# High and low parts of the context made on 128 partitions and moved to the stacked keys inside SBUF

**Trace summary.** One profiled execution on the slowest core, in us unless ns is written; L12 is line 12 of the kernel. 1 busy time (PEld: TensorE's weight loads), 2 busy tenths in 40 slices (PEclk: granted clock), 3 DMA queues, 4 the chain that ended last, 5 costly groups with the idle time before them and its releaser, 6 DMA issues.

```text
span 256.1 us, 4323 instructions
## 1 busy us (share of the span) xinstructions
PE 197.2 (77%) x1500; PEld 137.1 (54%) x1506; DVE 172.3 (67%) x371; ACT 146.8 (57%) x236; POOL 104.9 (41%) x201
## 2 busy tenths in 40 slices
PE   4883796899799989987987984948596887742675
PEld 3662694776588868765654562524253544220344
DVE  7243655444747544778858678888899995897751
ACT  7429368589444455343554522338394989725871
POOL 6202021111213222144125315846677577488850
PEclk9998899999999999999999999788687998996557
DMA  6846029326522590015661730642000000000011
GB/s 216 275 112 134 1 55 196 97 111 140 152 71 53 134 296 7 1 47 164 146 181 62 187 88 26 158 99 51 0 3 21 0 24 0 22 20 3 1 41 41
DMA packets 18357, 22.00 MB, mean 86 GB/s; under 512 B 1344, under 2 KB 14880, under 8 KB 18336
## 3 DMA queue, kind: packets, MB, share of 16 engines
q1 hardware_dynamic: 18336, 21.73, 31.7%
HBM read 12.19 MB, written 3.15 MB: 60 GB/s over the span
## 4 chain that ended last, share of the span: by engine, by line
PE 38%; DVE 25%; DMA 10%; ACT 8%; issue 7%; POOL 7%; SPq 3%; POOLq 0%; DVEq 0%; ACTq 0%
PE ps_g L975 12%; PE ps_g L965 7%; PE ps_t L1026 6%; PE ps_s L1009 6%; PE ps_v L1074 5%; DVE mx L785 4%; DMA ctx_st<-in_ctx 3%; DVE xs L828 3%; DMA q_st<-neg 3%; PE ps_s L1014 2%; DMA k_st<-k_lo 2%; DMA w_attn<-in_L_attn_w_qkv 2%; DVE y L758 2%; POOL sc L499 2%; DVE stats L745 2%
## 5 line engine op out<-in xcount | busy, mean ns | idle before, releaser
L631 ACT ACTIVATE probs<-ps_t 128x384 f32<-128x384 f32 (+1 forms) x96 | 49.0, 527 | 40.7 <-PE ps_t L1026 39.6
L782 DVE TENSOR_REDUCE mx<-ps_s 128x3 f32<-128x384 f32 x64 | 34.9, 555 | 28.7 <-PE ps_s L1014 28.4
L1026 PE MATMUL ps_t<-q_st,k_st 128*128 128x256 f32 x192 | 48.9, 339 | 4.4 <-DMA q_st<-neg 2.5
L484 POOL TENSOR_SCALAR_AFFINE_SELECT probs<-probs 128x512 f32<-128x512 f32 x32 | 20.7, 650 | 68.7 <-ACT probs L631 68.6
L1009 PE MATMUL ps_s<-k_st,q_st 128*128 128x256 f32 x192 | 41.3, 298 | 7.9 <-DMA k_st<-k_lo 4.4
L1026 PEld LDWEIGHTS ps_t<-q_st,k_st 128*128 128x128 f32 x192 | 31.1, 199 | 16.3 <-ACT probs L631 9.5
L1009 PEld LDWEIGHTS ps_s<-k_st,q_st 128*128 128x128 f32 x192 | 31.4, 202 | 9.9 <-DVE mx L782 4.8
L491 POOL TENSOR_TENSOR rstd<-var_e,root 128x2 f32<-128x2 f32 (+1 forms) x16 | 10.1, 630 | 39.6 <-DVE var_e L753 39.6
L785 DVE TENSOR_REDUCE mx<-ps_s 128x2 f32<-128x512 f32 x32 | 21.8, 683 | 4.2 <-PE ps_s L1009 4.0
L1014 PE MATMUL ps_s<-mask,identr 128*128 128x256 f32 x64 | 18.3, 287 | 0.0
L1074 PE MATMUL ps_v<-probs,v_one 128*32 128x256 f32 (+1 forms) x256 | 17.0, 338 | 1.1 <-POOL probs L484 1.0
(11 more groups left out here) (115 smaller groups left out, 404.9 us busy)
## 6 DMA issues: line engine op xcount, KB each, us to landing
ctx_st<-in_ctx SPq DMA_DIRECT2D x12, 256.0 KB, 4.0
q_st<-scratch SPq DMA_DIRECT2D x12, 256.0 KB, 4.1
w_raw<-in_L_ffn_w SPq DMA_DIRECT2D x2, 1024.0 KB, 6.6
q_st<-q_hi SPq DMA_DIRECT2D x8, 256.0 KB, 3.6
k_st<-k_hi SPq DMA_DIRECT2D x8, 256.0 KB, 4.5
xs<-in_x SPq DMA_DIRECT2D x4, 256.0 KB, 5.3
q_st<-q_lo SPq DMA_DIRECT2D x4, 256.0 KB, 4.2
k_st<-k_lo SPq DMA_DIRECT2D x4, 256.0 KB, 5.1
```

Of the source, the lines that this page charges most:

```text
L484: pool.affine_select(out=p, in_=p, compare_op=ALU.is_ge, fill=0.0, base=0, pattern=[[0, 2], [0, C], [1, P]], channel_multiplier=-1).then_i ...
L631: act.activation(prob(un, i), src, ACT.Exp, scale=SCALE1 if un.kind == "self" else SCALE2).then_inc(s["exp_done"], 1)
L782: dve.tensor_reduce(mx[:, un.u % 2, i, :], tile[:, P:512].rearrange("p (n k) -> p n k", n=3), AX.X, ALU.max).then_inc(s["s_free"], 1)
L1026: last = pe.matmul(tile[:, a:a + 256], k[:, n * P:(n + 1) * P], q[:, :], start=True, stop=True)
```

**Starting point.**

| what | before |
|---|---|
| time, median of 3 | 257.72 us |
| profiled execution / its span | 257.8 / 256.1 us |
| busy in the span: PE, DVE, ACT, POOL | 197.2, 172.3, 146.8, 104.9 us |
| 60 to 90 us (self-attention): PE, DVE busy of 30.00 | 28.05, 19.03 us |
| 132 to 150 us (cross-attention): PE, DVE busy of 18.00 | 14.35, 11.62 us |
| 170 to 190 us: PE, DVE busy of 20.00 | 15.61, 17.52 us |
| 190 to 212 us: PE, DVE, ACT busy of 22.00 | 17.48, 20.38, 17.82 us |
| 212 to 256 us (end, feed-forward): PE, DVE, ACT, POOL of 44.00 | 25.84, 27.93, 27.05, 26.72 us |
| loads into ctx_st, 256 KB each, issue to landing | 12, median 4.0 us |
| moves q_hi to q_st, 256 KB each, within SBUF | 8, median 3.6 us |
| median landing of the stores of y_hi to scratch, and of the loads from it | 2.2, 4.1 us |

**Task.**

```python
x = x + self_attention(_layernorm(x), w_qkv, w_o)       # 16 heads, causal
x = x + cross_attention(_layernorm(x), ctx, ctx)        # below
x = x + feed_forward(_layernorm(x), w1, b1, w2, b2)     # 8-bit codes, gelu

def cross_attention(q, k, v):          # q: b, 256, 256; k = v = ctx
    qh = q.reshape(b * 8, 32, 256)     # 8 heads of 32 rows
    kh = k.reshape(b * 8, 32, 256)
    vh = v.reshape(b * 8, 32, 256)
    qk = einsum('bdm,bdn->bmn', qh, kh) / sqrt(32)
    ret = einsum('bmn,bcn->bcm', softmax(qk), vh)
    return ret.reshape(b, 256, 256)
```

**Modification.** The context is no longer loaded in stacked form. The rows that the transposes use (`ctx_raw`) are loaded with a head's rows strided over the partitions, so that partition 4d + h holds row d of head h, in two transfers of one half each. ACT copies them to a high part `ctx_hi` and DVE subtracts to a low part `ctx_lo`, each once per batch row, on 128 partitions and 512 values. Three transfers per batch row within SBUF bring them to `k_st`: two of the high part, one of the low part. The stacked rows are now interleaved (partition 3d + g in place of 32g + d), and within a batch row the heads are ordered h, c in place of h + 4c. The steps stand at -4, -4, -3 and -2 units before the unit `n1 + b + b // 2`, thus in units 4 to 10, counted from 0. The scratch of y2 has the same grouping, and ACT's copy of the transposed context becomes two copies that undo the order of the rows.

```diff
...
     "proj": (3, 4.5), "norm2": (4, 2.5), "store2": (4, 6), "q2": (0, 2.05),
-    "first k2": (-2, 4.5), "k2": (-2, 0.7), "load2": (-3, 4.4), "ctx_t": (-2, 7.7),
+    "ctx_hi": (-4, 4.7), "ctx_lo": (-4, 6.7), "ctx_t": (-3, 0.7), "k2": (-2, 0.15),
     "norm3": (3, 0.05), "codes": (3, 1.9), "turn1": (3, 3.2), "up": (3, 4.3), "gelu": (3, 9), "peak": (4, 2.4),
     "round": (4, 4.5), "codes2": (5, 0.05), "turn2": (5, 1.8), "down": (5, 3.7),
...
             place(2 * b, name, name, b)
         put(max(2 * b + 5, n1 - 2 + b // 2 * 2), PLACES["q2"][1], "q2", b)
-        place(n1 + b, "ctx_t", "ctx_t", b)
-        if b >= 1:
-            place(n1 + 2 * b, "load2", "load2", b)
+        for name in ("ctx_hi", "ctx_lo", "ctx_t", "k2"):
+            place(n1 + b + b // 2, name, name, b)
         for c in range(2):
             v = n1 + 2 * b + c
-            if b == 0:
-                place(v, "first k2", "k2", b, c)
-            else:
-                place(v, "k2", "k2", b, c)
             for name in ("norm3", "codes", "turn1", "up", "gelu", "peak", "round", "codes2", "turn2", "down"):
                 place(v, name, name, b, c)
     slots = {u: [step for _, _, step in sorted(placed[u])] for u in placed}
...
         y2_lo = sb("y2_lo", [P, C, D], F32R)
         ctx_raw = sb("ctx_raw", [P, 2, C, D])
         ctx_t = sb("ctx_t", [P, B, 2, S])
-        ctx_st = sb("ctx_st", [MAXROW, H2, D])
+        ctx_hi = sb("ctx_hi", [P, 2, C, D], F32R)
+        ctx_lo = sb("ctx_lo", [P, 2, C, D], F32R)
         def cross(st, b):
-            return st[:, b // 2].rearrange("p (b h) c t -> p b (h c) t", b=2)[:, b % 2]
+            return st[:, b // 2].rearrange("p (b h) c t -> p b h c t", b=2)[:, b % 2]
         def cross_free(eng, b):
...
                 if b >= 2:
                     wait_gen_done(sp, ("ctx_t", b - 2))
-                sp.dma_start(ctx_raw[:, b % 2], ctx[b].rearrange("(c p) n -> p c n", p=P)).then_inc(s["ctx_in"][b], 16)
-            def load_stack(b):
-                if b >= 1:
-                    sp.wait_ge(s["k2_ready"], C * b)
-                for g in range(3):
-                    sp.dma_start(ctx_st[R2 * g:R2 * (g + 1)],
-                                 ctx[b].rearrange("(h d) n -> d h n", d=R2)).then_inc(s["ctx_st_in"][b], 16)
+                    sp.wait_ge(s["ctx_lo_ready"], b - 1)
+                for c in range(C):
+                    rows = bass.AP(tensor=ctx.tensor, offset=ctx.offset + (b * S + c * P) * D,
+                                   ap=[[D, R2], [R2 * D, P // R2], [1, D]])
+                    sp.dma_start(ctx_raw[:, b % 2, c], rows).then_inc(s["ctx_in"][b], 16)
+            def k2_stack(b):
+                cross_free(sp, b)
+                for g, part, ready in ((0, ctx_hi, "ctx_hi_ready"), (2, ctx_hi, "ctx_hi_ready"), (1, ctx_lo, "ctx_lo_ready")):
+                    sp.wait_ge(s[ready], b + 1)
+                    sp.dma_start(cross(k_st, b)[g:MAXROW:3].bitcast(F32), part[:, b % 2].bitcast(F32)).then_inc(s["k2_in"][b], 16)
             def restack(b, name):
...
                         st[g:MAXROW:SPREAD, b % 2].bitcast(F32), part[:].bitcast(F32)
                     ).then_inc(s[done][b], 16)
+            def regrouped(b, part, order):
+                return scratch[b, part].rearrange("(d h c) f -> " + order, d=R2, c=C)
             def y2_store(b):
                 sp.wait_ge(s["y2_hi_ready"], b + 1)
-                sp.dma_start(scratch[b, 0].rearrange("(c p) f -> p c f", p=P),
+                sp.dma_start(regrouped(b, 0, "h d c f"),
                              y2_hi[:].bitcast(F32)).then_inc(s["y2_out"][b], 16)
                 sp.wait_ge(s["y2_lo_ready"], b + 1)
-                sp.dma_start(scratch[b, 1].rearrange("(c p) f -> p c f", p=P),
+                sp.dma_start(regrouped(b, 1, "h d c f"),
                              y2_lo[:].bitcast(F32)).then_inc(s["y2_out"][b], 16)
             def y2_stack(b):
                 sp.wait_ge(s["y2_out"][b], 32)
                 cross_free(sp, b)
                 for g, part in enumerate((0, 0, 1)):
-                    sp.dma_start(cross(q_st, b)[R2 * g:R2 * (g + 1)].bitcast(F32),
-                                 scratch[b, part].rearrange("(h d) f -> d h f", d=R2)).then_inc(s["q2_in"][b], 16)
+                    sp.dma_start(cross(q_st, b)[g:MAXROW:3].bitcast(F32), regrouped(b, part, "d h c f")).then_inc(s["q2_in"][b], 16)
             def max_rows(un, half):
...
                                           pattern=[[-1, P]], channel_multiplier=1)
             last.then_inc(s["const_ready"], 1)
             signalled = {}
-            def lo_context(b, c):
-                pool.wait_ge(s["k2_hi_ready"], C * b + c + 1)
-                k2 = cross(k_st, b)[R2:2 * R2, 4 * c:4 * c + 4]
-                pool.wait_ge(s["mask_done"], 4 * 2 * B)
-                for name, count in signalled.items():
-                    pool.wait_ge(s[name], count)
-                pool.tensor_tensor(k2, ctx_st[R2:2 * R2, 4 * c:4 * c + 4], k2.bitcast(F32),
-                                   ALU.subtract).then_inc(s["k2_ready"], 1)
-                pool.wait_ge(s["k2_ready"], C * b + c + 1)
             def causal(un, i):
...
                 if name == "ctx_t":
                     k, tile = gen((name, b))
                     wait_gen_full(act, k)
-                    act.activation(ctx_t[:, b], tile.rearrange("p (k t) -> p k t", k=2), ACT.Copy).then_inc(gen_free[k % 2], 1)
+                    for n in range(2):
+                        last = act.activation(ctx_t[:, b, n].rearrange("p (c h d) -> p c d h", c=C, d=R2),
+                                              tile[:, n * 256:(n + 1) * 256].rearrange("p (c d h) -> p c d h", c=C, d=R2), ACT.Copy)
+                    last.then_inc(gen_free[k % 2], 1)
+            def high_context(b):
+                act.wait_ge(s["ctx_in"][b], 32)
+                if b >= 2:
+                    act.wait_ge(s["k2_in"][b - 2], 48)
+                act.activation(ctx_hi[:, b % 2], ctx_raw[:, b % 2], ACT.Copy).then_inc(s["ctx_hi_ready"], 1)
             def pads(st, buf, scale, ready):
...
                     dve.wait_ge(s["y2_out"][b - 1], 32)
                 dve.tensor_copy(y2_hi[:], y2[:]).then_inc(s["y2_hi_ready"], 1)
-            def split_context(b, c):
-                dve.wait_ge(s["ctx_st_in"][b], 48)
-                cross_free(dve, b)
-                of = slice(4 * c, 4 * c + 4)
-                k2 = cross(k_st, b)
-                dve.tensor_copy(k2[0:MAXROW, of], ctx_st[:, of]).then_inc(s["k2_hi_ready"], 1)
-                if b == 0:
-                    dve.wait_ge(s["k2_hi_ready"], C * b + c + 1)
-                    dve.tensor_tensor(k2[R2:2 * R2, of], ctx_st[R2:2 * R2, of], k2[R2:2 * R2, of].bitcast(F32),
-                                      ALU.subtract).then_inc(s["k2_ready"], 1)
+            def split_context(b):
+                dve.wait_ge(s["ctx_hi_ready"], b + 1)
+                if b >= 2:
+                    dve.wait_ge(s["k2_in"][b - 2], 48)
+                dve.tensor_tensor(ctx_lo[:, b % 2], ctx_raw[:, b % 2], ctx_hi[:, b % 2].bitcast(F32),
+                                  ALU.subtract).then_inc(s["ctx_lo_ready"], 1)
             def norm3(b, c):
                 link(normalise(2, b, y3, c))
...
                     pe.wait_ge(s["k_stacked"][nx.b], 48)
                 if i == 0 and nx and nx.kind == "cross":
                     pe.wait_ge(s["q2_in"][nx.b], 48)
-                    pe.wait_ge(s["k2_ready"], C * nx.b + nx.c + 1)
+                    pe.wait_ge(s["k2_in"][nx.b], 48)
                 if i == 0 and un:
                     pe.wait_ge(row_in[0], 16 * (u + 1))
                 if un and i == un.heads // 2:
...
```

More of the change, by code:

```diff
@@ L287, in decoder @@
             wqkv_in wo_in w1_in w2_in sign_done
-            y1_ready q_hi_ready k_hi_ready y2_hi_ready y2_lo_ready k2_hi_ready k2_ready
+            y1_ready q_hi_ready k_hi_ready y2_hi_ready y2_lo_ready ctx_hi_ready ctx_lo_ready
             s_full s_free mx_ready t_full exp_done mask_done pv_full sum_ready rec_ready
@@ L294, in decoder @@
         s = {name: sem(name) for name in names}
-        for name in ("x_in", "q_stacked", "k_stacked", "ctx_in", "ctx_st_in", "y2_out", "q2_in"):
+        for name in ("x_in", "q_stacked", "k_stacked", "ctx_in", "k2_in", "y2_out", "q2_in"):
             s[name] = [sem(f"{name}{b}") for b in range(B)]
@@ L328, in stack_tiles @@
                 else:
-                    q = cross(q_st, un.b)[:, 4 * un.c + i, :]
-                    k = cross(k_st, un.b)[:, 4 * un.c + i, :]
+                    q = cross(q_st, un.b)[:, i, un.c, :]
+                    k = cross(k_st, un.b)[:, i, un.c, :]
                 tiles.append((q, k))
@@ L394, in max_rows @@
                 else:
-                    at = 4 * un.c + n * half
-                    dst = cross(q_st, un.b)[MAXROW:MAXROW + 1, at:at + n, :]
+                    dst = cross(q_st, un.b)[MAXROW:MAXROW + 1, n * half:n * (half + 1), un.c, :]
```

(16 more changed lines are left out.)

**Estimate beforehand.** DVE was taken to set the pace from 150 to 170 us, PE before 122 us. Some 18 us off DVE, 55% or 10 us reaching the end, less 1, gave about 9 us gained: 249.0 us, range 243.5 to 254.5.

**Outcome.** Slower: a run takes 3.2% more time than it did.

The changed kernel takes 266.04 us (median of 4 runs, 265.87 to 266.32), the kernel before 257.89 us in the same comparison (4 runs, 257.18 to 258.18): a ratio of 1.032, 95% interval 1.028 to 1.036. It is slower by 8.2 us.

What follows compares the result with a forecast made beforehand.

Steps and rivals of the forecast that it cites:

- the twelve new ones: Transfers inside SBUF replacing as many loads of equal size, 3.6 us against 4.0, and starting a unit ahead.
- The strongest way to the other side: Three transfers per batch row and their 0.6 us issues delay maxima PE needs in self-attention; near 260 us; slower: 0.06.
- The other half of that way: In cross-attention ACT takes over as the limit, part of the slower case ending near 260 us.
- what is taken from DVE: From 117 to 190 us, casts, subtractions, load waits and lengthening beside POOL go: some 18 us of DVE's time.
- the lengthening by POOL: Five meetings with POOL's subtractions lengthen DVE's work by an estimated 7.5 us, about 0.7 to 2.1 us each.
- the waits for the loads of `ctx_st`: DVE's waiting for these loads, from 117 to 190 us, is removed: 2.1 us.
- the four subtractions: Added on DVE, 128 x 512 each, estimated at 0.7 us each, all but the last mostly beside self-attention.
- DVE held by POOL: DVE is held while POOL works on the same memory; the addition at 164.36 us takes 2.50 us, alone 0.43.
- 55% should reach the end: Of the 18 us off DVE, 10 us shorten the kernel, as PE and its waits for maxima come next.
- the context part: The new loading and splitting of the context makes the kernel about 9 us faster.
- the end after it: The stretch after 212 us keeps its length.
- the term for the busier start: A charge of 1 us against the gain, for the busier start.

**Why the prediction was wrong.**

**The main cause of the slower kernel is the store of y2 to its scratch, for which the prediction had no term.** In the new grouping "(d h c) f -> h d c f" its outermost dimension is 4. The store then keeps 4 of the 16 DMA engines busy (share 0.26, 100 GB/s, against 0.74 and 262 GB/s before) and holds back the small row of maxima issued behind it, 6.71 us from issue to landing in the chain that ended last. PE waits 15.1 us for such rows in place of 2.5. With this grouping alone the kernel before took 269.5 us, 4.9% or 12.6 us more than without it. With the scratch laid out so that a store has 128 rows outermost, and all else as in the changed kernel, the time was 251.1 us, 2.2% or 5.7 us under the kernel before beside it. With the layout kept and each store cut into four transfers of 32 rows, the ratio was the same 0.978. So the grouping costs a factor 1.032 / 0.978 = 1.056, about 14 us, on top of the new context path, and the context path alone gives a factor 0.978. The page "DMA: Bandwidth & Descriptors" of the Trainium skill, section "Rules for kernel authors", has the rule: an outermost dimension of size c under 16 confines a transfer to at most c engines. The trace agrees: 4 of 16 is 0.25, and 0.26 was measured.

**The failed step.** The prediction summed work of the engines and said of transfers only that the twelve new ones replace as many of equal size. It read the diff of the scratch as a matter of layout. The bytes and the number of these stores were indeed the same; their shape was not. The row in which it could be seen was that of the store's landing, 2.2 us before, for which I worked out no new value. From the issue of the first of two such stores to the loads that wait for them it took 8.5 us, where the kernel before took 3.5 and 4.1 us.

**The strongest way to the other side** was a delay of the rows of maxima, and that was the way it went, to 266 us where 260 was said. That it came true is in part luck, as the cause given, three transfers of context per batch row and their issues, can account for a smaller part only: with the stores spread PE still waits 7.4 us for the rows, 2.46 us of it at 125 us, behind these transfers and those of y2. The other half of that way, ACT as the new limit in cross-attention, did not come where the time was lost: from 150 to 170 us ACT is busy 5.06 of 20 us.

**Right: what is taken from DVE.** Of busy time, the casts (5.5 us), the subtractions (2.8) and the lengthening by POOL (7.5) went off and 2.8 us came on, 13.0 us less in sum. DVE's busy time fell by 12.1 us, the waits for the loads of `ctx_st` went, and the four subtractions took 0.69 us in the median where 0.7 was estimated.

**Right, and its worth put too small: DVE held by POOL.** I had read from one addition of 2.50 us, which ended 0.29 us after POOL's subtraction, that DVE is held while POOL works, and put 7.5 us of DVE's time on it, of which 55% should reach the end. With POOL's subtractions cut to 8 of 256 columns and nothing else changed, DVE's busy time fell by 8.0 us, so that the 7.5 us were about right, and the kernel before fell from 257.6 to 248.3 us. So these subtractions, with all that they held, were worth 9.4 us of the end, by themselves as much as the prediction gave to all terms together. The sum had no term for POOL's own time. The run takes away POOL's own 12.9 us along with the hold on DVE, and doesn't part the two. The page "SBUF — State Buffer" of the Trainium skill, section "Who interferes with whom", says that DVE's operation on two inputs in SBUF contends with POOL's reads, and that the loser fully blocks; the trace agrees: the three additions took 1.81 to 2.50 us and ended 0.28 to 0.29 us after POOL's subtraction, and took 0.43 us once POOL's piece was short.

**Right in direction for the context part, too large in size.** The prediction was 9 us gained. With the stores spread the kernel gained 5.7 us (2.8 to 8.5 us by the interval of the ratio). In spans (256.1 to 250.8 us, 5.3 less) the terms are: the first maximum of cross-attention comes at 126.22 in place of 122.28 us, 3.9 us lost where I had charged 1; from there to the last maximum it takes 76.7 in place of 83.8 us, 7.1 gained; the end after it takes 47.9 in place of 50.0 us, 2.1 gained where I had said it keeps its length. In the changed kernel the same three are 4.2 us lost (126.50 us), 4.0 us lost (87.9 in place of 83.8) and nothing (50.0 and 50.0), together the 8.2 us measured. So the term for the busier start was the one most out of size. Making POOL's subtractions small gained 9.4 us by itself, with the old path in place, so the new path gives back some of what it takes away.

What stays open: how the 3.9 us at the start of cross-attention divide between the context's transfers and their new places. No run moved one without the other. The traces show that the delay grows during self-attention: the rows of maxima issued at 86.89 and 101.11 us before are issued at 88.18 and 102.42 us in the changed kernel, 1.3 us later, and DVE forms the row that PE waits for at 125 us at 119.86 in place of 117.00 us, 2.9 us later. So most of the 3.9 us is there before that row is issued, which leaves about 1 us to its landing.

**What to carry to other kernels.**

When a diff rearranges one side of a transfer, write down the outermost dimension of both sides before and after, and look at the DMA share while it runs: a share that stands at 4/16 with an outermost dimension of 4 points to the shape. The share alone does not settle it, as the store in four pieces stood at 0.5 with up to 16 packets under way. Ask next which small transfer is issued behind it and who waits for that one; here 2 KB held up all of PE. And a POOL operation that looks free because POOL is idle half the time can be the dearest line of the kernel if DVE's lines beside it grow from 0.43 to 2.5 us.

**What the runs showed of the hardware that was not expected.**

- A store of 256 KB with 4 as outermost dimension ran at 96 to 104 GB/s on a DMA share of 0.25 to 0.27, in both kernels that had it, and its first 3 us moved less; two of them took 8.5 us, which is 62 GB/s (an estimate from the issuer's timeline). As four transfers of 64 KB a store ran at 129 to 133 GB/s on a share of 0.5.
- A row of 2 KB issued 0.6 us after the second of two such stores landed 6.71 us after its issue, though the DMA share was at most 0.26 in every stretch of 1 us from 172 to 178 us.
- Six subtractions of POOL on 32 partitions and 1,024 values, 14.3 us of an engine busy 41% of the span, were worth 9.4 us of the end when they were cut to 8 of 256 columns.
